# Decoder layer on one core: fewer idle products around the routing, the last quad's scaling shared out, the last output stored by tile

## The chip, the core and the metric

The kernel runs on one core of one Trainium2 chip. A core has TensorE (PE, matrix products; PEld is its weight loading), VectorE (DVE), ScalarE (ACT), GpSimd (POOL) and SyncE (SP, which here only issues DMAs), each with an instruction stream of its own; they meet through semaphores. The metric is the device time of one execution in microseconds; lower is better. A profiled execution records every instruction, the DMA packets and the clock that TensorE was granted: 1.00 is 2.4 GHz, 0.50 is 1.2 GHz.

## What is computed

One decoder layer over x of 256 x 8 x 256 (2048 tokens of width 256), in float32. The three sublayers, each on a layer-normed input and with a residual:

```python
x = x + attn(layernorm(x), W_qkvb, W_o, ln_g, ln_b)     # fast-weight memory, 16 heads of 64, then a layer norm
x = x + xattn(layernorm(x), ctx_768, Wq, Wk, Wv, Wout, bout)   # softmax attention, 8 heads of 128
x = x + ffn(layernorm(x), router_w, w1, w2)             # 8 experts, top 1, capacity 256

def ffn(x, router_w, w1, w2):                           # E = 8, C = 256, F = 1024
    probs = softmax(x_flat @ router_w);  expert_idx = argmax(probs);  gate = probs[expert_idx]
    pos = running count of earlier tokens with the same expert;  keep = pos < C
    expert_in[expert_idx, pos] += x_flat * keep
    hidden = gelu(expert_in @ w1[e]);  expert_out = hidden @ w2[e]
    return expert_out[expert_idx, pos] * gate * keep
```

## The kernel before

Three Python blocks run one after another; the last two matter here. `cross_block` does the cross attention in 128 slots (8 heads x 16 tiles of 128 tokens) and behind the last slot drains: output projection, norm, routing and the scatter of the rows to the experts' DRAM buffer `expert_in`. `expert_block` then runs the 8 experts. Between blocks all engines meet at a barrier (line 802 closes `cross_block`).

Every product is made from split operands: a tile is written as a high part (`HI`, ScalarE's copy, rounded to float32r) and a low part (`LO`, the difference, by VectorE or GpSimd), and three products (`PARTS`) stand for one. A transpose or a plain float32 product shows as two records in the trace.

**The drain.** The 16 tiles go in four quads of four. The table `ROUTING` gives for each step and quad the slot behind the last one at which each engine does it; an engine's own stream has the order of the code within a slot. For quad `q`:

- `row_transposes` and `row_logits` (TensorE, lines 1566 and 1577), with `copy_zt` of ScalarE (1731) between them; the logits of a product have 8 columns. They lie in `rp[q]`, banks of the tile `xa_S` or `xa_mxp`.
- `choose` (VectorE, 1396 to 1409): row maximum, one-hot `oh`, running sums `pre`. For quad 3 it is followed by `deviations_of_rows` (1385 to 1388), whose last instruction, the shifts, raises `rstd_rows`.
- `positions` (TensorE, 1585 and 1586), then `place_rows` (VectorE, 1413 to 1419): slots `sloti`, and at its end the reciprocal of the gate, which waits for `expd` and raises `gated`.
- `scale_rows`: the normed row is written to columns 0:D of the tile `ex_z`. GpSimd does it for quads 0 and 1, ScalarE (1723) for quads 2 and 3. `row_exp` (ScalarE, 1737) sums the exponentials for the gate and raises `expd`.
- `scatter` (GpSimd, 1207): four indirect DMAs, one per tile. After the last one GpSimd raises `sent`.

`keep_busy(n)` (1591) issues n products of the identity with itself into a bank that nobody reads. There are 7 behind the logits of quads 2 and 3, 7 behind the last positions, 7 each after the two parts of `e_hi` (ScalarE's high parts of the first expert's weights, 1746), 7 after `sent` and 7 after the first `e_lo` (VectorE's low parts, 1423). `expert_block` begins with 10 more (2002). "The third quad" is q = 2, "the fourth" q = 3.

**The experts.** Each row of `expert_in` has 514 floats: 256 of the normed row, 256 of the residual (`X1`), the gate and the token number. Expert e uses buffers i = e % 2. TensorE transposes the rows (1973), makes `H` in 48 products (1984), transposes the next expert's rows, and makes the output `Yp[i]` in 48 products (1996), with the hidden index f outside and the two row tiles k inside. ScalarE applies GELU and splits; VectorE makes the low parts of the hidden rows (1910), of `x` (1902) and of `w2` (1896), and the output (1920); GpSimd makes those of `w1` (1870) and scatters the output to DRAM (1882), one indirect DMA per tile. SyncE loads the weights and rows two experts ahead. ScalarE's first work in the block is the high part of expert 1's `w1` (1933), ahead of the split of expert 0's rows (1946).

The two loads of rows for experts 0 and 1 are issued by SyncE at 1146, after all scatters have landed.

## Time and profile before

| | |
|---|---|
| median of 3 runs | 1388.83 us (1387.59 to 1389.63) |
| the profiled execution's own time | 1392.71 us |
| its span, first to last instruction | 1390.9 us |
| mean granted clock of TensorE | 0.995 |
| TensorE busy | 1336.2 us, 96% |
| VectorE, ScalarE, GpSimd busy | 1115.6, 897.1, 869.0 us |
| the routing's drain behind the last slot, to the barrier | about 1217 to 1285 us |
| the eight experts | 1285 us to the end |

Times inside the trace are microseconds from the start of the span. A row of the timeline gives the start, the time from the first start to the last end of a merged run of instructions, the engine, the line, the operation with output and input tiles, how many, and in brackets the idle time ahead of it with what ended it ("issue" where nothing that the profile shows was waited for). The profiled execution is one, and 3.9 us longer than the median of the others, so differences are taken inside it and then set against the median.

### The profile page before, as it was taken

The page shows a single profiled execution, that of the slowest core. Times are in us where ns is not written, and L with a number is a line of the kernel's source. Part 1 is how long each engine was busy: PE and PEld are TensorE (multiplying, and loading weights), DVE is VectorE, ACT ScalarE, POOL GpSimd, SP SyncE. Part 2 cuts the span into 40 slices and gives each one's busy share as a digit, 9 for nine tenths or more (in the row PEclk, how much of TensorE's full clock was granted, in tenths as well). Part 3 has the DMA queues.
Part 4 walks back from the last instruction along what each step waited for, and adds up shares of the span by engine and source line. Part 5 has one row for each costly group of instructions (what it writes and reads, how often), then busy time and mean ns, then how long its engine had stood idle before and what let it go on. Part 6 is the DMA issues. An engine that isn't in the chain of part 4 may idle for free. (4 is left out here: it accounts for less than half of the span.)

```text
span 1390.9 us, 20769 instructions
## 1 busy us (share of the span) xinstructions
PE 1336.2 (96%) x7378; PEld 1100.8 (79%) x7378; DVE 1115.6 (80%) x1722; ACT 897.1 (64%) x1317; POOL 869.0 (62%) x532
## 2 busy tenths in 40 slices
PE   5999999999999999999999999999999999997997
PEld 4788888897887777777777777777777777776997
DVE  6799998957614888998989889898998989985554
ACT  4544434144555778777778878778777777665774
POOL 2211011122422599989989989989989989773553
PEclk9999999999999999999999999999999999998999
DMA  6502014135664898878888878878878878786572
GB/s 222 88 3 69 1 38 121 33 92 190 227 210 172 218 228 212 218 189 209 218 181 216 216 192 207 205 194 213 211 190 214 210 171 217 164 223 245 196 241 72
DMA packets 171970, 241.22 MB, mean 173 GB/s; under 512 B 34035, under 2 KB 77429, under 8 KB 171872
## 3 DMA queue, kind: packets, MB, share of 16 engines
q1 hardware_dynamic: 154640, 208.11, 59.4%
q10 hardware_dynamic: 15184, 25.96, 5.5%
q0 software_dynamic: 2048, 5.90, 1.1%
q8 instruction: 55, 0.90, 0.3%
q14 instruction: 43, 0.35, 0.1%
HBM read 64.79 MB, written 41.32 MB: 76 GB/s over the span
## 5 line engine op out<-in xcount | busy, mean ns | idle before, releaser
L1197 POOL TENSOR_TENSOR xa_pT<-xa_moved,xa_pT 128x1024 fp32r<-128x1024 f32 x246 | 586.1, 2406 | 32.1 <-ACT xa_pT L1699 29.0
L1526 PE MATMUL xa_S<-xa_kT,xa_qT 128*128 128x512 f32 x1536 | 395.0, 406 | 11.0 <-ACT xa_probs L1705 9.5
L1705 ACT ACTIVATE xa_probs<-xa_S,xa_mx_nb_rinv 128x1024 f32<-128x1024 f32 x256 | 286.1, 1118 | 171.1 <-DVE xa_mx_nb_rinv L1317 171.0
L1543 PE MATMUL xa_O<-xa_pT,xa_v 128*128 128x512 f32 x1536 | 373.8, 392 | 1.0 <-DVE xa_pT L1370 1.0
L1526 PEld LDWEIGHTS xa_S<-xa_kT,xa_qT 128*128 128x128 f32 x1536 | 283.9, 188 | 98.5 <-ACT xa_probs L1705 38.1
L1543 PEld LDWEIGHTS xa_O<-xa_pT,xa_v 128*128 128x128 f32 x1536 | 288.1, 188 | 65.8 <-DVE xa_pT L1370 1.4
L1327 DVE STREAM_TRANSPOSE xa_tq<-xa_probs 128x1024 f32<-128x1024 f32 x256 | 316.7, 1237 | 13.2 <-ACT xa_probs L1705 5.5
L1699 ACT ACTIVATE xa_pT<-xa_moved 128x1024 fp32r<-128x1024 f32 x254 | 253.8, 1050 | 0.7 <-DMA xa_moved<-xa_tq 0.5
L1312 DVE TENSOR_REDUCE xa_mx_nb_rinv<-xa_S 128x1 f32<-128x1024 f32 x128 | 155.5, 1215 | 76.6 <-PE xa_S L1526 74.3
L1314 DVE TENSOR_REDUCE xa_mxp<-xa_S 128x1 f32<-128x1024 f32 x128 | 157.5, 1230 | 16.5 <-PE xa_S L1526 16.5
L497 PE MATMUL fw_pp<-fw_hT,fw_wqk 128*128 128x512 f32 x384 | 97.8, 404 | 7.2 <-DVE fw_hT L637 4.4
L353 POOL COPY fw_DR<-fw_tmp 128x6 f32<-128x6 f32 (+1 forms) x80 | 15.8, 198 | 140.0 <-DVE fw_tmp L662 140.0
L497 PEld LDWEIGHTS fw_pp<-fw_hT,fw_wqk 128*128 128x128 f32 x384 | 70.8, 191 | 24.5 <-DVE fw_F L647 3.8
L411 ACT ACTIVATE fw_ebuf<-fw_pp 128x1024 f32<-128x1024 f32 x32 | 32.8, 1025 | 80.8 <-PE fw_pp L497 78.8
L1192 POOL TENSOR_TENSOR xa_qT<-xa_chunk,xa_qT 128x512 fp32r<-128x512 f32 x31 | 40.3, 1301 | 50.7 <-ACT xa_qT L1689 50.7
L666 DVE TENSOR_REDUCE fw_DR<-fw_tmp 128x48 f32<-128x384 f32 (+1 forms) x80 | 71.1, 929 | 0.0
L526 PEld LDWEIGHTS fw_gr<-fw_F 64*128 64x128 f32 x1024 | 59.6, 188 | 11.3 <-issue 11.3
L1649 ACT ACTIVATE ci_outs<-xa_Y 128x512 f32<-128x512 f32 x64 | 38.1, 599 | 46.0 <-PE xa_Y L1479 43.0
L1555 PE MATMUL xa_Y<-xa_wout,xa_oT 128*128 128x256 f32 x256 | 65.4, 379 | 1.6 <-ACT xa_oT L1713 1.2
L526 PE MATMUL fw_gr<-fw_F 64*128 64x65 f32 x1024 | 64.1, 275 | 0.0
L662 DVE TENSOR_TENSOR fw_tmp<-fw_gr,fw_gmask 128x390 f32<-128x390 f32 (+1 forms) x80 | 43.4, 583 | 23.6 <-PE fw_gr L526 23.6
L573 PE MATMUL fw_gr<-fw_wo,fw_oT 128*128 128x256 f32 x256 | 55.8, 380 | 1.4 <-ACT fw_oT L457 1.4
(235 smaller groups left out, 1785.9 us busy)
## 6 DMA issues: line engine op xcount, KB each, us to landing
xa_moved<-xa_tq SPq DMA_DIRECT2D x508, 256.0 KB, 4.6
heads_k<-ci_outs SPq DMA_DIRECT2D x32, 256.0 KB, 2.1
heads_v<-ci_outs SPq DMA_DIRECT2D x32, 256.0 KB, 2.3
heads_q<-ci_outs SPq DMA_DIRECT2D x32, 256.0 KB, 2.4
xa_chunk<-heads_v ACTq DMA_DIRECT2D x32, 256.0 KB, 3.6
ex_w1s<-in_L_ffn_w_dram SPq DMA_DIRECT2D x8, 1024.0 KB, 6.7
ex_w2s<-in_L_ffn_w_dram SPq DMA_DIRECT2D x8, 1024.0 KB, 9.5
xa_chunk<-heads_q ACTq DMA_DIRECT2D x31, 256.0 KB, 3.6
```

The lines of the kernel that those rows point to most:

```text
L497: last = pe.matmul(pp[:, m % 2, kind], wqk[a][:, kind, c, 2 * hp:2 * hp + 2], hT[b][:, c, cols], start=(n == 0), stop=(n == len(parts) - 1))
L526: last = pe.matmul(gr[:, r, g % 2, (k - a) * GCOL:(k - a + 1) * GCOL], F_[d, hp % 2, k, 0:2 * BLK], F_[d, hp % 2, k, BLK:BLK + GCOL], star ...
L666: dve.reduce_sum(DR[:, hg, a:b, h + r, 0:T], tmp[:, r, 0:b - a, 0:BLK].rearrange("p k (b t) -> p k t b", t=T), AX).then_inc(reduced, 1)
L1197: pool.tensor_tensor(quadrants(pT[LO], r), unit_moved(r), quadrants(pT[HI], r).bitcast(F32), ALU.subtract).then_inc(lo_ready, 1)
L1312: dve.reduce_max(mx[:, s % 2:s % 2 + 1], S[:, 0:2].rearrange("p a b -> p (a b)"), AX).then_inc(mx_ready, 1)
L1314: dve.reduce_max(mxp[:, s % 2:s % 2 + 1], S[:, 2:4].rearrange("p a b -> p (a b)"), AX) \
L1327: dve.transpose(tq[:, g % 2, :, u * JT // 2:(u + 1) * JT // 2, m].rearrange("p b j n -> p j b n"), probs[:, unit % RING].rearrange("p (j b ...
L1526: last = pe.matmul(S[:, k], qT[a][:, i // GT % 2, q], kT[b][h % 2][:, k * 512:(k + 1) * 512], start=(n == 0), stop=(n == 2))
L1543: last = pe.matmul(O[:], v[a][:, j * P:(j + 1) * P], pT[b][:, r % PRING, k], start=(j == 0 and n == 0), stop=(j == JT - 1 and n == 2))
L1555: last = pe.matmul(Y[k][:, m], oT[:, t * P:(t + 1) * P], woh[:], start=True, stop=True)
L1699: act.activation(quadrants(pT[HI], r), unit_moved(r), ACT.Copy).then_inc(hi_ready, 1)
L1705: act.activation(probs[:, unit % RING], S[:, 2 * u:2 * u + 2].rearrange("p a b -> p (a b)"), ACT.Exp, bias=nb[:, s % 2:s % 2 + 1], scale=S ...
```

## The change

Line numbers of the changed kernel are up to 31 higher. It has seven edits:

1. TensorE: no idle products behind the logits of quad 2. Behind those of quad 3 there are 3 in place of 7, into bank 3 of `xa_S`, with a wait for `gated` at 2 (that bank held the positions of quad 1).
2. TensorE: 4 in place of 7 idle products after the first `e_lo`, and 2 in place of 10 at the start of `expert_block`.
3. Quad 3: the first two of its tiles are scaled by VectorE in `place_rows`, ahead of the gate's reciprocal. ScalarE makes the exponentials first and then scales the other two. GpSimd waits for ScalarE's scaling only ahead of the third scatter.
4. VectorE: the low part of expert 0's `w2` moves from the end of `cross_block` to `expert_block`, behind the split of expert 0's rows.
5. GpSimd: its low part of expert 1's `w1` waits for that.
6. SyncE: expert 0's rows are loaded in two transfers, the 256 columns to be transposed first, then the other 258; VectorE waits for the second (`rest_in`) ahead of its first expert.
7. The last expert's output: k outside and f inside, each tile in its own bank (`Yp[k]`), finished, written by VectorE and scattered by GpSimd one by one.

```diff
             ins = [xe[i * CAP:(i + 1) * CAP].rearrange("(k p) d -> p k d", p=P) for i in range(2)]
+            sp.dma_start(xn[0][:, :, 0:D], ins[0][:, :, 0:D]).then_inc(x_in_experts[0], 16)
+            sp.dma_start(xn[0][:, :, D:ROW], ins[0][:, :, D:ROW]).then_inc(rest_in, 16)
+            sp.dma_start(xn[1][:], ins[1]).then_inc(x_in_experts[1], 16)
...
-                else:
-                    pool.wait_ge(last_scaled, q - 1)
+                elif q == 2:
+                    pool.wait_ge(last_scaled, 1)
                 for i in range(4 * q, 4 * q + 4):
+                    if i == TILES - 2:
+                        pool.wait_ge(last_scaled, 2)
...
+                if q == QUADS - 1:
+                    dve.wait_ge(rstd_rows, q + 1)
+                    for i in range(4 * q, 4 * q + 2):
+                        dve.tensor_scalar(rows[:, place_of(i), 0:D], rows[:, place_of(i), X1:X1 + D], rs[:, i, 0:1],
+                                          rrstd[:, i:i + 1], ALU.subtract, ALU.mult)
                 dve.wait_ge(expd, q + 1)
                 dve.reciprocal(rows[:, quad_rows(q), GATE], gate[:, quad(q)]).then_inc(gated, 1)
...
             expert_low(0, w1p, w1s)
-            expert_low(1, w2p, w2s)
...
                     row_logits(q)
-                    if q >= QUADS - 2:
-                        keep_busy(7)
+                    if q == QUADS - 1:
+                        pe.wait_ge(gated, 2)
+                        keep_busy(3, S[:, 3, 0:P])
...
             pe.wait_ge(e_lo, 1)
-            keep_busy(7)
+            keep_busy(4)
...
                     if q >= 2:
                         table(0, ACT.Exp)
+                    if q == 2:
                         scale_rows(q)
                 for q in due("exp", s):
                     row_exp(q)
+                    if q == QUADS - 1:
+                        scale_rows(q)
...
+            pool.wait_ge(w2_lo, 1)
             split_low(1, 1)
...
                 for k in range(CT):
+                    if not more:
+                        pool.wait_ge(y_ready, 2 + e + 1 + k)
...
+                if not more:
+                    for k in range(CT):
+                        dve.wait_ge(y_mm, 2 + e + 1 + k)
+                        dve.scalar_tensor_tensor(yb[i][:, k], Yp[k][:, k], xn[i][:, k, GATE:GATE + 1],
+                                                 xn[i][:, k, X1:X1 + D], ALU.mult, ALU.add).then_inc(y_ready, 1)
+                    return
...
-            dve.sem_inc(w2_lo, 1)
             split_x(0, 0)
+            dve.tensor_tensor(w2p[0][LO][:], w2s[0][:], w2p[0][HI][:].bitcast(F32), ALU.subtract).then_inc(w2_lo, 1)
+            dve.wait_ge(rest_in, 16)
...
+                if not more:
+                    for k in range(CT):
+                        for f in range(FC):
+                            if k == 0 and f % 2 == 0:
+                                pe.wait_ge(hid_lo, e * HU + f // 2 + 1)
+                            for n, (a, b) in enumerate(PARTS):
+                                last = pe.matmul(Yp[k][:, k], hid[i][a][:, f, k * P:(k + 1) * P], w2p[i][b][:, f],
+                                                 start=(f == 0 and n == 0), stop=(f == FC - 1 and n == 2))
+                        last.then_inc(y_mm, 1)
+                    return
...
-            for _ in range(10):
+            for _ in range(2):
                 pe.matmul(Yp[1][:, 0, 0:P], ident[:], ident[:], start=True, stop=True)
```

How the order on the engines changes, at three places. ScalarE at quad 3, from the square root to the first expert's weights, before:

```order
L1742 ACTIVATE ex_unused<-stats 128x1
L1723 ACTIVATE ex_z<-ex_z,ex_shift,ex_rstd 128x256 [waits ex_rstd_rows]
L1723 ACTIVATE ex_z<-ex_z,ex_shift,ex_rstd 128x256 x3
L1737 ACTIVATE ex_spent,ex_gate<-ex_ex,ex_rstd 128x8 [waits ex_rstd_rows,ex_shifted]
L1737 ACTIVATE ex_spent,ex_gate<-ex_ex,ex_rstd 128x8 x3
```

and now:

```order
L1750 ACTIVATE ex_unused<-stats 128x1
L1745 ACTIVATE ex_spent,ex_gate<-ex_ex,ex_rstd 128x8 [waits ex_rstd_rows,ex_shifted]
L1745 ACTIVATE ex_spent,ex_gate<-ex_ex,ex_rstd 128x8 x3
L1731 ACTIVATE ex_z<-ex_z,ex_shift,ex_rstd 128x256 [waits ex_rstd_rows]
L1731 ACTIVATE ex_z<-ex_z,ex_shift,ex_rstd 128x256
```

The exponentials stand ahead of the scaling, and two of four scalings are gone.

VectorE from the slots of quad 3 to its first instructions of `expert_block` (`ex_w1s`, `ex_w2s` are the weights as loaded, `ex_w1p`, `ex_w2p` their parts), before:

```order
L1416 SCALAR_TENSOR_TENSOR ex_sloti<-ex_over,ex_slot 128x4 [waits ex_rt]
L1419 RECIPROCAL ex_z<-ex_gate 128x4 [waits ex_expd]
L1423 TENSOR_TENSOR ex_w1p_3550<-ex_w1s_3545,ex_w1p_3549 128x2048 [waits ex_e_hi,ex_sent]
L1423 TENSOR_TENSOR ex_w2p_3554<-ex_w2s_3547,ex_w2p_3553 128x2048 [waits ex_e_hi]
L802 UNCONDITIONAL_BRANCH
L1892 UNCONDITIONAL_BRANCH [waits barrier_Pool_Activation_PE_DVE_SP_release]
L1902 TENSOR_TENSOR ex_xT<-ex_tp,ex_xT 128x256 [waits ex_xT_hi] x2
```

and now:

```order
L1419 SCALAR_TENSOR_TENSOR ex_sloti<-ex_over,ex_slot 128x4 [waits ex_rt]
L1424 TENSOR_SCALAR ex_z<-ex_z,stats,ex_rstd 128x256 [waits ex_rstd_rows]
L1424 TENSOR_SCALAR ex_z<-ex_z,stats,ex_rstd 128x256
L1427 RECIPROCAL ex_z<-ex_gate 128x4 [waits ex_expd]
L1431 TENSOR_TENSOR ex_w1p_3550<-ex_w1s_3545,ex_w1p_3549 128x2048 [waits ex_e_hi,ex_sent]
L802 UNCONDITIONAL_BRANCH
L1905 UNCONDITIONAL_BRANCH [waits barrier_Pool_Activation_PE_DVE_SP_release]
L1915 TENSOR_TENSOR ex_xT<-ex_tp,ex_xT 128x256 [waits ex_xT_hi] x2
L1945 TENSOR_TENSOR ex_w2p_3554<-ex_w2s_3547,ex_w2p_3553 128x2048
```

The low part of `w2` is behind the barrier and behind the split of `x`, and two scalings stand ahead of the reciprocal.

TensorE from the logits of quad 3 to the first expert's transposes, before:

```order
L1577 MATMUL xa_S<-ex_rw,ex_zt 128x8 x3
L1591 MATMUL xa_Y<-ident 128x128 x7
L1585 MATMUL xa_S<-ex_oh,ex_before 128x32 [waits ex_oh_ready]
...
L1591 MATMUL xa_Y<-ident 128x128 [waits ex_e_lo]
L1591 MATMUL xa_Y<-ident 128x128 x6
...
L2002 MATMUL ex_Y<-ident 128x128 x10
L1973 MATMUL ex_tp<-ident,ex_xn_3557 128x128 [waits ex_x_in0]
```

and now:

```order
L1584 MATMUL xa_S<-ex_rw,ex_zt 128x8 x3
L1598 MATMUL xa_S<-ident 128x128 [waits ex_gated]
L1598 MATMUL xa_S<-ident 128x128 x2
L1592 MATMUL xa_S<-ex_oh,ex_before 128x32 [waits ex_oh_ready]
...
L1598 MATMUL xa_Y<-ident 128x128 [waits ex_e_lo]
L1598 MATMUL xa_Y<-ident 128x128 x3
...
L2032 MATMUL ex_Y<-ident 128x128 x2
L1993 MATMUL ex_tp<-ident,ex_xn_3557 128x128 [waits ex_x_in0]
```

The positions stand behind three idle products and no longer behind seven, and the first expert's transposes behind two and no longer ten.

## Rows read from the trace of the kernel before

**Rows 1.** The chain of waits: start us, us, what ran.
```profile
1288.86 6.02 PE ex_H L1984 x48
...
1378.05 5.76 PE ex_Y L1996 x48
...
1383.84 0.48 DVE ex_yb L1920
```

**Rows 2.** Timeline at the third quad: start us, us, engine, line, operation, xcount.
```profile
1251.48 1.81 PE L1591 MATMUL xa_Y<-ident 128*128 128x128 f32 x14
...
1252.53 2.33 DVE L1370 TENSOR_TENSOR xa_pT<-xa_last,xa_pT 128x1024 fp32r<-128x1024 f32 x2
...
1253.78 3.06 PE L1543 MATMUL xa_O<-xa_pT,xa_v 128*128 128x512 f32 x12 [0.49 <-DVE xa_pT L1370]
```

**Rows 3.** Timeline, fourth quad, from its logits to its first scatter.
```profile
1267.38 3.33 PE L1591 MATMUL xa_Y<-ident 128*128 128x128 f32 x14
...
1268.69 0.57 DVE L1404 TENSOR_TENSOR ex_pre<-ex_pre,ex_oh 128x8 f32<-128x8 f32 x3
...
1270.77 2.08 ACT L1723 ACTIVATE ex_z<-ex_z,ex_shift,ex_rstd 128x256 f32<-128x256 f32 x4 [2.13 <-DVE ex_shift L1388]
...
1271.44 0.19 DVE L1413 TENSOR_TENSOR ex_oh<-xa_S,ex_oh 128x32 f32<-128x32 f32 x1 [0.71 <-PE xa_S L1586]
...
1272.09 0.16 DVE L1416 SCALAR_TENSOR_TENSOR ex_sloti<-ex_over,ex_slot 128x4 int32<-128x4 f32 x1
...
1273.88 1.89 ACT L1746 ACTIVATE ex_w1p<-ex_w1s 128x2048 fp32r<-128x2048 f32 x1
...
1274.01 0.18 DVE L1419 RECIPROCAL ex_z<-ex_gate 128x4 f32<-128x4 f32 x1 [1.76 <-ACT ex_spent L1737]
...
1274.99 0.97 POOL L1207 DMA_INDIRECT expert_in<-ex_z,ex_sloti  x1 [11.17 <-DVE ex_z L1419]
```

**Rows 4.** Line 1302, VectorE's scaling of rows earlier on: ns min/median/max.
```profile
L1302 DVE TENSOR_SCALAR ci_z<-hall,ci_mv,ci_rstd x16: 399/405/411, 365.9 to 370.8; 128x256 f32<-128x256 f32 x16
```

**Rows 5.** Timeline from the last scatter to the first expert.
```profile
1275.83 8.30 PE L1591 MATMUL xa_Y<-ident 128*128 128x128 f32 x56 [2.48 <-ACT ex_w1p L1746]
...
1278.83 0.97 POOL L1207 DMA_INDIRECT expert_in<-ex_z,ex_sloti  x1 [0.30 <-issue]
...
1279.95 2.29 DVE L1423 TENSOR_TENSOR ex_w1p<-ex_w1s,ex_w1p 128x2048 fp32r<-128x2048 f32 x1 [5.76 <-issue]
...
1281.40 0.90 SPq L1146 DMA_DIRECT2D ex_xn<-expert_in  x2
...
1282.16 2.28 DVE L1423 TENSOR_TENSOR ex_w2p<-ex_w2s,ex_w2p 128x2048 fp32r<-128x2048 f32 x1
...
1284.89 1.91 ACT L1933 ACTIVATE ex_w1p<-ex_w1s 128x2048 fp32r<-128x2048 f32 x1 [5.80 <-SPq L1854]
...
1284.91 2.47 PE L2002 MATMUL ex_Y<-ident 128*128 128x128 f32 x20 [0.79 <-PEq L802]
...
1287.64 0.66 ACT L1946 ACTIVATE ex_xT<-ex_tp 128x256 fp32r<-128x256 f32 x2 [0.83 <-PE ex_tp L1973]
```

**Rows 6.** DMA view of 1280 to 1290, GB/s in 40 slices of 0.25 us.
```profile
GB/s 0 206 280 107 0 0 0 0 0 66 90 148 288 370 362 395 403 362 395 395 403 387 99 82 0 147 213 0 98 180 328 393 410 410 393 459 410 430 336 373
```

**Rows 7.** Timeline of the last expert: VectorE's last piece, GpSimd's last scatter.
```profile
1379.33 0.69 DVE L1910 TENSOR_TENSOR ex_hid<-ex_H,ex_hid 128x512 fp32r<-128x512 f32 x1 [0.73 <-ACT ex_hid L1954]
...
1386.87 0.97 POOL L1882 DMA_INDIRECT out_dram<-ex_yb,ex_to  x1 [0.30 <-issue]
```

**Rows 8.** Windows: stretch, its us, PE busy (count), granted clock, DMA share, GB/s.
```profile
24.90:27.70 2.80, 0.08 (x1) 1.00 0.00 0
...
1265.20:1271.70 6.50, 6.05 (x28) 0.50 0.53 196
...
1273.40:1275.20 1.80, 0.00 (x0) 1.00 0.00 0
...
1275.50:1278.60 3.10, 2.77 (x13) 0.50 0.38 147
```

More of the change, by code:

```diff
@@ L783, in cross_block @@
 def cross_block(nc, x, ln_g, ln_b, bout, w_q, w_out, r_w, w1, w2, out, wst, wkv, cnat, ident, hall, stats, qd, kd, vd, xe,
-                w1s, w2s, w1p, w2p, xn, x_in_experts):
+                w1s, w2s, w1p, w2p, xn, x_in_experts, rest_in):
     with ExitStack() as ctx:
@@ L1144, in _ @@
             sp.wait_ge(scattered, 16 * TILES)
-            for i in range(2):
-                sp.dma_start(xn[i][:], xe[i * CAP:(i + 1) * CAP].rearrange("(k p) d -> p k d", p=P)) \
-                    .then_inc(x_in_experts[i], 16)
+            ins = [xe[i * CAP:(i + 1) * CAP].rearrange("(k p) d -> p k d", p=P) for i in range(2)]
+            sp.dma_start(xn[0][:, :, 0:D], ins[0][:, :, 0:D]).then_inc(x_in_experts[0], 16)
+            sp.dma_start(xn[0][:, :, D:ROW], ins[0][:, :, D:ROW]).then_inc(rest_in, 16)
+            sp.dma_start(xn[1][:], ins[1]).then_inc(x_in_experts[1], 16)
             for i in range(2):
@@ L1586, in positions, with keep_busy @@
                 pe.matmul(rp[q], ones[:], pre[:, quad(q)], start=False, stop=True).then_inc(pos_mm, 1)
-            def keep_busy(n):
+            def keep_busy(n, bank=Y[1][:, 0, 0:P]):
                 for _ in range(n):
-                    pe.matmul(Y[1][:, 0, 0:P], ident[:], ident[:], start=True, stop=True)
+                    pe.matmul(bank, ident[:], ident[:], start=True, stop=True)
             for s in range(END):
@@ L1721, in scale_rows @@
                 act.wait_ge(rstd_rows, q + 1)
-                for i in range(4 * q, 4 * q + 4):
+                for i in range(4 * q + (2 if q == QUADS - 1 else 0), 4 * q + 4):
                     last = act.activation(rows[:, place_of(i), 0:D], rows[:, place_of(i), X1:X1 + D], ACT.Identity,
@@ L1789, in _, with expert_block @@
             table(1, ACT.Gelu_apprx_tanh)
-def expert_block(nc, w1, w2, out, ident, xe, w1s, w2s, w1p, w2p, xn, x_in):
+def expert_block(nc, w1, w2, out, ident, xe, w1s, w2s, w1p, w2p, xn, x_in, rest_in):
     with ExitStack() as ctx:
@@ L1989, in expert @@
                 pe.wait_ge(w2_lo, e + 1)
-                pe.wait_ge(y_ready, e + 1)
+                pe.wait_ge(y_ready, e + 1 if more else e + 2)
+                if not more:
[8 more added lines that the diff above has]
+                    return
                 for f in range(FC):
@@ L2031, in decoder_kernel @@
         x_in = [ctx.enter_context(nc.semaphore(f"ex_x_in{i}")) for i in range(2)]
+        rest_in = ctx.enter_context(nc.semaphore("ex_rest_in"))
         cross_block(nc, x, ln_g, ln_b, b_out, w_q, w_out, router_w, w1, w2, out, wst, wkv, cnat, ident, hall, stats, qd, kd, vd, xe,
-                    w1s, w2s, w1p, w2p, xn, x_in)
-        expert_block(nc, w1, w2, out, ident, xe, w1s, w2s, w1p, w2p, xn, x_in)
+                    w1s, w2s, w1p, w2p, xn, x_in, rest_in)
+        expert_block(nc, w1, w2, out, ident, xe, w1s, w2s, w1p, w2p, xn, x_in, rest_in)
 _INS = ['x', 'ctx_768', 'L0_attn_W_qkvb', 'L0_attn_W_o', 'L0_attn_ln_g', 'L0_attn_ln_b', 'L0_xattn_Wq', 'L0_xattn_Wk',
```

## The prediction

> **What bounds the kernel now.** I read the chain of waits first. Its last piece is TensorE from one end to the other: from 1288.86 the experts' products run back to back, 48 of them in 6.02 or 5.76 us a half [rows 1]. So a later start or an earlier start of the first expert passes through to the end unchanged, and so does the tail behind the last product. Nothing that the change does inside the six middle experts can matter. What is to be read is three places: the drain of the routing (rows of quads 2 and 3, up to the scatter), the seam between the two blocks, and the tail. In each the question is which engine's wait ends last. Then I read the granted clock at those places, since the change takes away TensorE's idle products, which only keep that engine busy.
>
> **Fourth quad, up to its first scatter.** Today TensorE's seven idle products behind the logits run from 1267.38 for 3.33 us, to 1270.71, at half clock; the one-hot sums that the positions need are ready at 1268.69 + 0.57 = 1269.26 [rows 3]. So the positions stand about 1.2 us behind idle work. Three products take 3/7 of 3.33 = 1.4 us and end at 1268.8, ahead of the sums. The new wait on the second gate is long met. But VectorE is not free for the slots until it has made the shifts, which release ScalarE at 1270.77. So the first slot instruction moves only from 1271.44 to about 1270.8, and the slots are done 0.7 us earlier, at 1272.25 - 0.7 = 1271.6.
>
> Then the two new scalings on VectorE. The trace has none at this place; the same operation and shape took 0.405 us earlier [rows 4], so two cost 0.8 us and end at 1272.4. ScalarE, which scaled four tiles in 2.08 us before it could start the exponentials, now starts these at 1270.77. They lasted from 1272.85 to about 1273.9 before [rows 3], so 1.1 to 1.2 us; they now end at 1272.0. VectorE is later, and the reciprocal of the gates runs at 1272.4 in place of 1274.01: **1.6 us** earlier. If VectorE's scalings were free it would be 2.0, if they took twice that, 0.8. GpSimd's first scatter follows 1.0 us after the reciprocal's start as today (1274.01 to 1274.99), and the four of them stay 1.28 apart. ScalarE's two remaining tiles end at 1273.1; the third scatter that waits for them would not start before 1275.9, so that wait costs nothing, with 2.8 us of cover.
>
> **The seam.** GpSimd's `sent` moves from 1279.9 to 1278.3. VectorE's first low part, 2.29 us, ends at 1280.6. The second, 2.28 us, held the block until 1284.44 [rows 5] and now runs in the next block. What is late next is TensorE. Its idle products start when ScalarE has split `w1`: 1.89 us, now from about 1273.0, so at 1274.9 and not at 1275.83. There are 25 products, 50 records, where 28 stood. At half clock a record is 3.33/14 = 0.238 us; the clock is low until about 1278.7 today [rows 5, 8], and if that stays, 16 records are done by then. The rest of the 8.30 us group gives 44 records in 5.0 us, 0.115 each; 34 more take 3.9 us and end at 1282.6. The barrier takes 0.45 us behind the last engine today (1284.44 to 1284.89). The block then opens at 1283.05, **1.85 us** earlier. Bounds: VectorE alone would allow 1282.0 (2.9 us); with the clock low 3 us longer the products end at 1284.2 and the gain is 0.2.
>
> In the new block TensorE has 2 idle products for 10: 0.5 us for 2.47, a saving of 2.0. Only part of it counts. ScalarE's first work there is the split of the second expert's `w1`, 1.91 us, and the transposed rows come behind it in ScalarE's order. Today it is done at 1286.80 and waits until 1287.64 for TensorE [rows 5]. So of the 2.0 us only that wait of **0.84 us** is won, and ScalarE is late next, with TensorE idle for about 2.0 us ahead of it.
>
> VectorE's second low part now stands behind the split of `x`. It starts 3.1 us into the block and ends at 5.4; its first low part of the hidden rows is due at about 6.1, and TensorE wants `w2` at 3.2 + 6.0 + 0.4 = 9.6. Cover 0.7 us and 4.2 us. GpSimd's split of the second `w1` waits for it and ends at about 10, where expert 1 starts at 15. SyncE's load of the third `w2` is queued behind the same wait, 3 us later than now, and its reader comes a whole expert later. All that is hidden.
>
> **First expert's rows in two transfers.** SyncE issued both loads from 1281.40 [rows 5]. Summing the 0.25 us slices [rows 6], 262 KB (the half that the transposes need) had moved by 1283.55 and the whole 526 KB by 1284.25, thus 2.15 and 2.85 us after the issue. With the issue at 1279.8 that is 1281.9 or 1282.6; TensorE asks at 1283.6. The split wins **nothing**, since even the whole load is there a microsecond before. The extra issue costs SyncE 0.4 us ahead of the second expert's rows, needed 10 us later.
>
> **The tail.** Today both tiles of the last output are finished by the same product. Afterwards the first tile's output and scatter run under the second tile's 24 products (2.9 us). What drops out behind the last product is one VectorE operation, 0.44 to 0.48 us [rows 1], and one scatter with its gap, 0.97 + 0.30 us [rows 7]: **1.7 us**. Against it: the first tile uses up the hidden rows twice as fast. Its fourth pair is wanted at 1378.05 + 3 x 0.72 = 1380.21, and VectorE delivers that at 1379.33 + 0.69 = 1380.02 [rows 1, 7]. The cover is 0.2 us; a stall above 0.1 would surprise me. The landing behind the last scatter stays.
>
> **Third quad.** The seven products there ran from 1251.48 to 1253.29, and the next real products wait for VectorE until 1253.78 [rows 2]. Taking them out moves nothing directly: VectorE's low part of the last unit decides.
>
> The sum without any effect of the clock: 1.85 + 0.84 + 1.7 = **4.4 us** (the 1.6 us at the scatter is inside the 1.85).
>
> **The clock.** The change opens two idle stretches of TensorE: 2.2 us in the third quad (1251.6 to 1253.78) behind thin 8-column products, and 2.0 us between the first expert's transposes and its first product. Between 1273.4 and 1275.2 the engine was idle, and by 1275.5 the clock was at half, 1.2 GHz for 2.4, for the next 3.1 us and more. But at 24.9 to 27.7 it was idle for 2.8 us and stayed at 1.00 [rows 8]. The two rows bound the cost: nothing, or a low stretch. The short low stretch has 3.1 us; where TensorE is the bound that loses 1.55 us. The longer one, 6.5 us, loses 3.2. I take one short stretch over both places, **+1.5 us**: the expert's start is all TensorE, so there a fall counts in full, and the drain has waits on other engines in it. The page "TensorE: Matmul & The Clock Gate" of the Trainium skill (Part 1, What's actually happening) says that the default state is the throttled one and that activity releases it. It speaks against taking idle products away; by it alone the price would be that of a fall at both places, by the early row it would be none.
>
> Total: 4.4 - 1.5 = 2.9 us. The profiled execution took 1392.71 (span 1390.9), so its own sum is 1389.8. It lies 3.9 us above the median of the runs, 1388.83, and the forecast for the median is **1385.9**.
>
> **Rivals.** (B) No fall: the idle stretch at 24.9 speaks for it. 1388.8 - 4.4 = 1384.4. (C) A fall at both places, 3.1 us of loss: 1387.5. For it: the products in front of both stretches are thin or idle ones, as before the fall at 1275. Against: the third quad's second half waits on ScalarE and VectorE, which hide some. (D) The change doesn't do at the seam what it says: the 25 idle products run at half clock for longer, TensorE holds the barrier, and the block opens as late as now. Then 0.84 + 1.7 less one fall give 1388.8 - 1.0 = 1387.8. For it: they started at half clock today too. (E) The other side: TensorE stays low for the long kind of stretch (6.5 us) after the third quad and again at the first expert, at its first 48 products. That costs 6.4 us, 2.0 more than is won: 1390.8. It decides from 8.8 us of TensorE-bound work at half clock on; against it, dense products follow in both places.
>
> **How the numbers follow.** Forecast (one fall) 0.38, its own range 1385.1 to 1386.7; B 0.27; C 0.20; D 0.09; E 0.06. A measurement of this kernel tells 0.2% (2.8 us) from no change, so faster means under 1386.05. That takes all of B and somewhat over half of the forecast: 0.51. Slower is E: 0.06. The rest, 0.43, is within. The range must leave out at most 0.2: from 1383.8 (B with VectorE's bound at the seam in part) to 1388.2 (C and D with their margins); E and the edges stay outside.
>
> **What would show it.** Right: the reciprocal of the last gates about 1.6 us sooner after the fourth quad's logits; the block opening with TensorE, not VectorE, as its last engine; ScalarE's split of `x` starting directly behind its split of `w1`; one scatter behind the last product; a granted clock of 0.50 at one of the two new idle stretches. Wrong: the clock at 1.00 throughout or low at both; ScalarE idle ahead of the split of `x` (then the load of `x` or TensorE is late, and the two transfers matter); a wait of TensorE inside the last expert's first tile; the reciprocal held by the exponentials.

## The result and the profile after

| | median of the runs | ratio to before, 95% interval |
|---|---|---|
| before | 1389.07 us (1387.59 to 1390.96, 10 runs) | |
| changed | 1385.93 us (1383.78 to 1389.23, 10 runs) | 0.9978 [0.997, 0.9985] |

The change makes the kernel 3.1 us faster, and the median is the predicted one. Measured again later, on another chip, it was 1387.17 us against 1389.2, ratio 0.9984 [0.9975, 0.9993]. So the gain is 2 to 3 us, and the first number flatters the prediction a little (the second interval runs from 0.0007 to 0.0025, 1.0 to 3.5 us). How it comes about is not quite how it was predicted.

The profiled execution took 1389.23 us (span 1387.5), again 3.3 above its median. The timeline from the third quad to the first expert answers to [rows 2, 3, 5]:

```profile
1251.62 1.84 PE L1584 MATMUL xa_mxp<-ex_rw,ex_zt 128*128 128x8 f32 x16
...
1255.61 5.49 PE L1550 MATMUL xa_O<-xa_pT,xa_v 128*128 128x512 f32 x12 [2.15 <-DVE xa_pT L1373]
...
1265.63 1.91 PE L1584 MATMUL xa_S<-ex_rw,ex_zt 128*128 128x8 f32 x16
...
1267.39 0.92 PE L1598 MATMUL xa_S<-ident 128*128 128x128 f32 x6
...
1269.38 0.64 PE L1592 MATMUL xa_S<-ex_oh,ex_before 128*128 128x32 f32 x2 [1.07 <-DVEq L1408]
...
1271.28 0.16 DVE L1419 SCALAR_TENSOR_TENSOR ex_sloti<-ex_over,ex_slot 128x4 int32<-128x4 f32 x1
1271.36 0.73 DVE L1424 TENSOR_SCALAR ex_z<-ex_z,stats,ex_rstd 128x256 f32<-128x256 f32 x2
...
1272.10 0.18 DVE L1427 RECIPROCAL ex_z<-ex_gate 128x4 f32<-128x4 f32 x1
1272.96 1.89 ACT L1754 ACTIVATE ex_w1p<-ex_w1s 128x2048 fp32r<-128x2048 f32 x1
1273.08 0.97 POOL L1210 DMA_INDIRECT expert_in<-ex_z,ex_sloti  x1 [4.80 <-DVE ex_z L1427]
...
1274.90 7.54 PE L1598 MATMUL xa_Y<-ident 128*128 128x128 f32 x50 [1.31 <-ACT ex_w1p L1754]
...
1278.04 2.29 DVE L1431 TENSOR_TENSOR ex_w1p<-ex_w1s,ex_w1p 128x2048 fp32r<-128x2048 f32 x1 [5.75 <-POOL ex_nobody L1248]
1280.33 0.38 SPq L1146 DMA_DIRECT2D ex_xn<-expert_in  x1
...
1282.87 1.91 ACT L1953 ACTIVATE ex_w1p<-ex_w1s 128x2048 fp32r<-128x2048 f32 x1 [4.71 <-SPq L1865]
...
1284.69 0.64 ACT L1966 ACTIVATE ex_xT<-ex_tp 128x256 fp32r<-128x256 f32 x2
...
1285.90 3.29 PE L2004 MATMUL ex_H<-ex_xT,ex_w1p 128*128 128x256 f32 x15 [1.89 <-DVE ex_xT L1915]
```

The last engine before the barrier is now TensorE (1274.90 + 7.54 = 1282.44); VectorE is done at 1280.33. In the new block ScalarE's two splits run back to back and TensorE is idle for 1.89 us in front of the first expert. The first row of the weighted sums (line 1550) shows the price: 5.49 us where they took 3.06 [rows 2].

The windows of the changed kernel, as in [rows 8], here with every engine (us, busy time and count of PE, PEld, DVE, ACT and POOL, granted clock, DMA share, GB/s):

```profile
1254.80:1261.40 6.60, 5.79 (x16) 4.64 (x16) 3.77 (x13) 4.17 (x15) 4.07 (x4) 0.50 1.07 378
...
1268.40:1278.40 10.00, 7.71 (x34) 7.42 (x35) 3.68 (x21) 8.36 (x16) 4.01 (x5) 0.50 0.33 125
1278.60:1285.30 6.70, 4.96 (x43) 4.57 (x41) 1.95 (x2) 2.43 (x3) 0.00 (x0) 1.00 0.56 176
1285.50:1288.70 3.20, 2.80 (x13) 2.81 (x14) 2.54 (x3) 0.00 (x0) 0.57 (x1) 0.50 0.77 282
```

The clock is at half in the third quad (6.6 us of it in the first row), through 10 us of the drain behind the fourth logits, and for the first 13 products of the first expert.

The end, from the chain of waits, answers to [rows 1, 7]:

```profile
1376.31 5.90 PE ex_Y L2017 x48
1382.20 0.03 issue
1382.23 0.49 DVE ex_yb L1935
...
1383.51 0.97 POOL out_dram L1895
```

Behind the last product there is one output and one scatter: 2.28 us to the end of GpSimd, where it was 1386.87 + 0.97 - 1383.82 = 4.02.

### The profile page after: what moved, and what is told of

The parts are those of the page before. It is cut to its first block and busy times, and to the rows that moved or that the text cites. A ratio compares the mean times of both kernels' runs of the same rounds, so it can differ in the third digit from the quotient of the medians.

```text
span 1387.5 us, 20682 instructions
## 1 busy us (share of the span) xinstructions
PE 1336.3 (96%) x7334; PEld 1100.2 (79%) x7334; DVE 1116.3 (80%) x1724; ACT 895.8 (65%) x1315; POOL 869.0 (63%) x532
## 5 line engine op out<-in xcount | busy, mean ns | idle before, releaser
L1198 POOL TENSOR_TENSOR xa_pT<-xa_moved,xa_pT 128x1024 fp32r<-128x1024 f32 x246 | 586.1, 2405 | 32.3 <-ACT xa_pT L1707 29.1
L353 POOL COPY fw_DR<-fw_tmp 128x6 f32<-128x6 f32 (+1 forms) x80 | 15.7, 197 | 141.9 <-DVE fw_tmp L662 141.9
```

What stands on the lines that cost most here:

```text
L1198: pool.tensor_tensor(quadrants(pT[LO], r), unit_moved(r), quadrants(pT[HI], r).bitcast(F32), ALU.subtract).then_inc(lo_ready, 1)
```

## Where each execution stands

Two profiled executions can't be subtracted blindly here, so I put all of them on one scale: us behind the start of the third quad's logits (line 1584; 1577 before), which nothing in the change touches. "Opens" is the start of ScalarE's `w1` split, "H" the start of the first expert's products and how long its 48 took. "Half clock" is how many us the granted clock was at 0.50 (from the windows view, good to 0.2 us): in the third quad, from the fourth quad to the barrier, and behind the barrier.

| kernel | 4th logits end | opens | H, its us | half clock, us | median us |
|---|---|---|---|---|---|
| before | 17.7 | 35.1 | 39.1, 6.02 | 0, 10.2, 0 | 1389.1 |
| e4: before, tail by tile | 13.5 | 30.8 | 34.8, 6.02 | 0, 3.4, 0 | 1387.84 |
| e3: before, no cover of quad 2 | 15.0 | 32.4 | 36.3, 6.01 | 3.4, 3.4, 0 | 1391.37 |
| changed | 15.9 | 31.3 | 34.3, 7.24 | 6.8, 10.2, 3.4 | 1385.93 |
| e12: changed, again | 15.9 | 31.0 | 34.0, 6.02 | 6.8, 10.2, 0 | 1387.17 |
| e1: with cover of quad 2 | 13.5 | 29.1 | 32.1, 7.42 | 0, 10.2, 3.4 | 1385.85 |
| e2: with both covers | 13.5 | 29.2 | 32.2, 6.02 | 0, 10.2, 0 | 1384.66 |
| e5: e2, one transfer | 13.5 | 28.0 | 31.8, 6.00 | 0, 3.4, 0 | 1384.80 |
| e6: e2, low part of `w2` back | 13.8 | 29.3 | 32.3, 6.01 | 0, 6.8, 0 | 1385.49 |
| e7: e2, scaling back | 13.5 | 29.8 | 32.9, 6.02 | 0, 10.2, 0 | 1385.58 |
| e8: e2, faster seam | 13.5 | 27.6 | 30.6, 6.02 | 0, 0, 0 | 1383.29 |
| e9: e8, one transfer | 13.5 | 27.7 | 33.1, 6.00 | 0, 0, 3.4 | 1385.49 |
| e10: e8, low part of `w2` back | 13.5 | 28.9 | 33.0, 6.00 | 0, 0, 3.2 | 1386.02 |
| e11: no cover at all | 15.1 | 29.1 | 32.2, 7.46 | 3.4, then 20.4 across the barrier | 1386.69 |

Behind the first expert's 48 products nothing differs but the tail: from their end to the end of the span it is 94.3 to 94.4 us in all twelve profiles with the new tail and 96.0 in the two with the old one, though H starts anywhere from 1281.2 to 1288.9 us.

The first row stands out. In the profiled execution of before the drain ran 4.2 us longer than in e4, whose code is the same up to there. ScalarE's copies of the fourth quad's transposes started 2.0 and 2.6 us behind those; in e4, e3, e2 and the changed kernel they follow at once. Before, then e4 (timeline):

```profile
1260.20 0.66 PE L1566 MATMUL xa_S<-ident,ex_z 128*128 128x128 f32 x4 [0.68 <-DVE ex_z L1348]
...
1262.85 0.60 ACT L1731 ACTIVATE ex_zt<-xa_S 128x512 f32<-128x512 f32 x1 [5.38 <-PE xa_S L1566]
```

```profile
1260.34 0.66 PE L1566 MATMUL xa_S<-ident,ex_z 128*128 128x128 f32 x4 [0.19 <-DVE ex_z L1348]
...
1261.03 0.60 ACT L1731 ACTIVATE ex_zt<-xa_S 128x512 f32<-128x512 f32 x1 [2.93 <-PE xa_S L1566]
```

Of the 4.2 us, 3.4 are there when the second copy starts, and 0.8 more come from the clock, which fell there at 1265.0, so that the last eight records of the logits took 1.87 us. That accounts for the 3.9 us by which that execution lay above the median. Why the two copies came late in it stays open. What follows compares with e4.

## Experiments

**Covers.** e1 puts the seven idle products back behind the logits of quad 2; e2 adds seven behind the first expert's transposes; e3 takes those of quad 2 out of the kernel before.

e1 and e2, and the second piece e2 alone:

```diff
                     row_logits(q)
+                    if q == QUADS - 2:
+                        keep_busy(7)
...
             transpose_x(0, 16)
+            for _ in range(7):
+                pe.matmul(Yp[1][:, 0, 0:P], ident[:], ident[:], start=True, stop=True)
```

e3:

```diff
                     row_logits(q)
-                    if q >= QUADS - 2:
+                    if q == QUADS - 1:
                         keep_busy(7)
```

> The changed kernel with one part undone: seven idle products stand again behind the third quad's logits. My theory: without them TensorE's clock falls at the last unit's twelve products (5.49 us in place of 3.06 in the changed kernel's trace), so here these take 3.1 us at a granted clock of 1.00, and the kernel gains about 1 us on the changed one: 1385 against 1385.9. Rival 1: the drain waits on ScalarE and VectorE there and the fall is hidden: within 0.3 us of the changed kernel. Rival 2: the idle products themselves hold TensorE's later signals back (in the trace of the kernel before, ScalarE's copies of the fourth quad start 2.0 and 2.6 us behind the transposes they copy, in the changed kernel's 0.0): then the late copies come back and this kernel is 1 us or more slower than the changed one, about 1387.

> The changed kernel with the seven idle products behind the third quad's logits put back, and seven more behind the first expert's transposes, in the 1.9 us in which TensorE waits there for the split of the rows. My theory: no clock fall at either place, the first expert's first 48 products take 5.7 to 6.0 us and not 7.24, and the time is 1384.4 (the sum of the prediction without any fall). Rival 1 (a fall costs nothing, since something else is late): 1385.9 as the changed kernel. Rival 2 (the seven products at the expert's start end after the rows are split and delay the experts): up to 0.5 us slower than the changed kernel.

> The kernel before with one part of the change alone: no idle products behind the third quad's logits. My theory: the clock falls at the last unit's products in most executions and the kernel is slower than before by about 1 us, 1390. Rival 1 (hidden): 1389.0, no change. Rival 2 (the products hold later signals back): faster than before by 1 to 2 us, 1387.5, with ScalarE's copies of the fourth quad right behind the transposes.

Measured: e1 1385.85 us, ratio 0.9976 [0.9965, 0.9988]; e2 1384.66, 0.9966 [0.9954, 0.9978]; e3 1391.37, 1.0015 [1.0006, 1.0024], all against 1389.16. So the third quad's idle products carry 2.2 us in the kernel before, twice what was expected, with an interval that does not reach 1. In e1 the third quad is clean (3.02 us), as was expected, but its median is not 1 us below the changed kernel's first one: 1385.85 for 1385.93. Against the second one, 1387.17, it is 1.3 us below. Its profile has a fall at the expert's start, as the changed kernel's first one had:

```profile
1266.20:1276.20 10.00, 8.55 (x38) 8.25 (x39) 3.81 (x17) 7.54 (x16) 4.01 (x5) 0.50 0.51 182
1283.30:1286.50 3.20, 3.20 (x15) 3.20 (x16) 2.05 (x1) 0.33 (x1) 1.06 (x1) 0.51 0.63 237
```

With both covers, e2's 48 products take 6.02 us, and what is left of low clock is in the drain:

```profile
1265.80:1275.80 10.00, 8.63 (x39) 8.34 (x40) 3.86 (x16) 7.46 (x15) 4.00 (x5) 0.51 0.55 199
1276.00:1282.70 6.70, 5.95 (x52) 5.59 (x50) 1.60 (x4) 2.46 (x3) 0.00 (x0) 1.00 0.71 200
1282.80:1288.70 5.90, 5.90 (x50) 5.90 (x51) 3.56 (x4) 3.54 (x6) 3.76 (x1) 1.00 0.71 245
```

The e2 total, 4.5 us below before, is near the sum that the prediction made without any clock (4.4). Term by term, e2's trace against e4's and the old tail gives 17.3 - 15.7 = 1.7 from the fourth logits' end to the opening, 3.98 - 3.02 = 1.0 from there to H, and 96.0 - 94.4 = 1.6 at the tail: 4.3.

**The tail alone** (e4: the edits of lines 1895, 1935 and 2017 in the kernel before; nothing else).

```diff
+                if not more:
+                    for k in range(CT):
+                        for f in range(FC):
...
+                        last.then_inc(y_mm, 1)
+                    return
```

> The kernel before with one part of the change alone: the last expert's output tile by tile. My theory: one VectorE operation and one scatter leave the end, 1.7 us less 0.1 of waiting inside the first tile: 1387.4 against 1389.1, and behind the last product 5.3 us in place of 7.1. Rival (the first tile's scatter or its landing delays the second, or the twice as fast use of the hidden rows stalls TensorE): 0.5 us or less is won, 1388.6.

Measured: 1387.84 us, 0.9991 [0.9982, 1.0], 1.3 us, with an interval that reaches 1, so that the traces carry this term. Its chain of waits ends as that of the changed kernel does:

```profile
1374.42 5.90 PE ex_Y L2004 x48
...
1380.34 0.49 DVE ex_yb L1923
...
1381.62 0.97 POOL out_dram L1883
```

The 48 products take 5.90 us for 5.76, and 1.74 us drop out behind them: 1.6 by the trace.

**Parts of the new seam, each undone in e2.** e5 loads the first rows in one transfer; e6 puts the low part of `w2` back ahead of the barrier; e7 lets ScalarE scale all four tiles of quad 3 ahead of the exponentials, and VectorE none.

e5:

```diff
-            sp.dma_start(xn[0][:, :, 0:D], ins[0][:, :, 0:D]).then_inc(x_in_experts[0], 16)
-            sp.dma_start(xn[0][:, :, D:ROW], ins[0][:, :, D:ROW]).then_inc(rest_in, 16)
+            sp.dma_start(xn[0][:], ins[0]).then_inc(x_in_experts[0], 16)
...
-            dve.wait_ge(rest_in, 16)
```

e6:

```diff
             expert_low(0, w1p, w1s)
+            expert_low(1, w2p, w2s)
...
-            pool.wait_ge(w2_lo, 1)
...
-            dve.tensor_tensor(w2p[0][LO][:], w2s[0][:], w2p[0][HI][:].bitcast(F32), ALU.subtract).then_inc(w2_lo, 1)
```

e7:

```diff
-                if q == QUADS - 1:
-                    dve.wait_ge(rstd_rows, q + 1)
-                    for i in range(4 * q, 4 * q + 2):
...
             def scale_rows(q):
                 act.wait_ge(rstd_rows, q + 1)
-                for i in range(4 * q + (2 if q == QUADS - 1 else 0), 4 * q + 4):
+                for i in range(4 * q, 4 * q + 4):
```

> The kernel with both covers (e2), with expert 0's rows again in one transfer. My theory: the first expert's transposes wait for the barrier, not for the rows, so the same time as e2, 1384.6, within 0.3 us. Rival (the whole load lands behind the block's start): 0.5 to 1 us slower.

> The kernel with both covers (e2), with VectorE's low part of expert 0's w2 back at the end of the attention block and GpSimd's wait for it gone. In the trace of e2 VectorE ends the block at 1276.8 and TensorE's idle products at 1279.3. My theory: TensorE holds the barrier, so 2.3 us more of VectorE end at 1279.1, still ahead: no change, 1384.6, at most 0.3 us slower. Rival (the move is what opens the block earlier): 1.5 to 2 us slower, 1386.5.

> The kernel with both covers (e2), with the fourth quad's rows scaled by ScalarE alone and ahead of the exponentials, as before. The last gates' reciprocal should come 1.8 us later. My theory: since TensorE's products start with ScalarE's split of w1, which moves by only about 0.9 us, the block opens 0.9 us later, and the kernel is 0.9 us slower than e2: 1385.5. Rival (the scatter is the bound): the whole 1.8 us, 1386.4. Rival 2 (idle products hide all of it): 1384.6.

Measured against 1389.49: e5 1384.8, 0.9966 [0.9952, 0.9979]; e6 1385.49, 0.9973 [0.9961, 0.9984]; e7 1385.58, 0.9975 [0.9965, 0.9985]. The medians of e5, e6 and e7 lie 0.1, 0.8 and 0.9 us above e2's, and the intervals can't tell any of them from e2. The traces say more. In e7 the reciprocal comes 6.5 us behind the end of the fourth quad's logits, in e2 4.6. So the new order and the sharing together, which e7 undoes both, are worth 1.9 us at the scatter; 16.3 - 15.7 = 0.7 of it reaches the opening. In e6 VectorE, and not TensorE as was expected, ends the block (1279.96 for 1278.97), yet H stands only 0.1 us later on the scale, in a profile whose clock was low for 6.8 us where e2's was for 10.2. e5 shows something that its median hides:

```profile
1280.17 0.68 PE L2032 MATMUL ex_Y<-ident 128*128 128x128 f32 x4 [0.52 <-PEq L802]
1281.98 0.66 PE L1993 MATMUL ex_tp<-ident,ex_xn 128*128 128x128 f32 x4 [1.12 <-DMA ex_xn<-expert_in]
```

The transposes wait 1.12 us for the rows, and from the opening to H it is 3.80 us, 3.02 in e2: 0.8 us gets through. It doesn't show on the scale, since the clock was low for only 3.4 us in this drain and the block opened 1.2 us sooner than e2's. That may be chance: nothing that e5 changes lies ahead of that stretch.

**A faster seam.** In the changed kernel and in e2 TensorE holds the barrier, and half clock is a large part of why: it ends 1.9 to 2.5 us behind VectorE's low part of `w1` in the profiles with 10.2 us of half clock (changed, e12, e1, e2) and 1.2 us behind it in e5 and e6, with the same 25 idle products. e8 spends more of them where TensorE is idle anyway and fewer where they stand in the way: in the order of the diff, behind the fourth logits, behind the last positions, after each part of `e_hi`, after `sent`, after `e_lo`.

```diff
-                        keep_busy(3, S[:, 3, 0:P])
+                        keep_busy(7, S[:, 3, 0:P])
...
-            keep_busy(7)
+            keep_busy(18)
...
-                keep_busy(7)
+                keep_busy(6)
...
-            keep_busy(7)
+            keep_busy(6)
...
-            keep_busy(4)
+            keep_busy(2)
```

> The kernel with both covers (e2), with the idle products set anew: 7 and not 3 behind the fourth quad's logits, 18 and not 7 behind its positions, then 6, 6, 6 and 2 in place of 7, 7, 7 and 4. TensorE should be done with them when VectorE is done with its low part. My theory: the clock stays at 1.00 through the drain, the block opens 0.45 us behind VectorE, 2.0 us earlier than in e2, and the time is 1382.8. Rival (rows not there, or a clock fall at the seam takes it back): 1384 or more.

Measured: 1383.29 us, 0.996 [0.9946, 0.9973], the fastest kernel here, 6.2 us below before. The clock holds, and TensorE ends at 1277.63, only 0.8 us behind VectorE (1276.87). Two things changed at once, the clock and the count (20 products for 25 behind ScalarE's split of `w1`), and no run parts them:

```profile
1263.90:1278.10 14.20, 11.86 (x96) 10.91 (x95) 6.31 (x24) 9.39 (x18) 4.73 (x6) 1.00 0.53 192
```

```profile
1266.40 4.26 PE L1598 MATMUL xa_Y<-ident 128*128 128x128 f32 x36
...
1276.92 0.71 PE L1598 MATMUL xa_Y<-ident 128*128 128x128 f32 x4 [0.72 <-DVE ex_w1p L1431]
...
1278.16 1.91 ACT L1955 ACTIVATE ex_w1p<-ex_w1s 128x2048 fp32r<-128x2048 f32 x1 [3.44 <-SPq L1867]
```

**Parts undone in the faster seam, and the changed kernel again.** e9 is e5's edit and e10 e6's, both in e8; e11 is the changed kernel without any idle products in the drain; e12 is the changed kernel itself.

e11:

```diff
-                        keep_busy(3, S[:, 3, 0:P])
...
-            keep_busy(7)
...
-                keep_busy(7)
...
-            keep_busy(7)
...
-            keep_busy(4)
```

> The fast seam (e8) with the first expert's rows loaded in one transfer again. In e8 the block opens at about 1278.2 and TensorE asks for x at once; SyncE's load is issued when the last scatter has landed, and the whole load needs 2.85 us, the half 2.15. Theory 'the load is late now': the transposes wait for x, the first product starts 0.5 to 0.9 us later than in e8, median 1383.8 to 1384.2. Rival 'the split of w1 on ScalarE (1.9 us) covers it': transposes late by less than that, no change, 1383.3. Rival from the one-transfer run before (e5, same as e2): ScalarE's w1 split ends later than the transposes do in either case, so 1383.3.

> The fast seam (e8) with VectorE's low part of w2 back in the routing block. Theory 'VectorE is the bound once TensorE is out of the way': 2.28 us more on VectorE ahead of the barrier (it ended at 1276.9 in e8, TensorE at 1277.6), so the block opens about 1.5 to 1.8 us later and the median is 1384.8 to 1385.1. Rival 'still TensorE': no change, 1383.3. Against e2 the same edit cost 0.8 us.

> The changed kernel with the idle products taken out behind the fourth quad's logits, its positions and in the seam too (none left in the drain). Leaves no part of the result out. Theory 'idle products pay through the clock at the expert's start only': the barrier goes with VectorE, block opens 2 to 2.5 us earlier than in the changed kernel, but the positions and the first expert run at half clock for up to a long low stretch: 5 us of loss at most, so 1384 to 1389, most likely 1386.5. Rival 'the engine recovers by itself as soon as real products come': 1383.5. Profile: granted clock 0.50 from about 1266 into the first expert.

> The changed kernel once more, for a second profile beside the others on one chip. If its first profile (three low stretches, 1389.2) was one of its slow ends, this one shows a span of 1383 to 1385 and a fall in at most two places; if the falls belong to the kernel, the drain is low for about 10 us again and the expert's start falls too. Median 1385.9 as before.

Measured against 1389.2: e9 1385.49, 0.9973 [0.9964, 0.9983]; e10 1386.02, 0.9974 [0.9965, 0.9984]; e11 1386.69, 0.9982 [0.9973, 0.9991]; e12 1387.17, 0.9984 [0.9975, 0.9993], 1.3 us above what was expected. e9 and e10 are 2.2 and 2.7 us above e8, each more than every expectation (e8 was measured on another chip, and the intervals of the ratios overlap). The traces say where the surplus can come from. In e9 TensorE waits for the rows, the clock falls, and the seven covering products run at half clock in the way of the expert:

```profile
1276.97 0.38 SPq L1146 DMA_DIRECT2D ex_xn<-expert_in  x1
...
1280.77 1.11 PE L1993 MATMUL ex_tp<-ident,ex_xn 128*128 128x128 f32 x4 [1.13 <-DMA ex_xn<-expert_in]
...
1281.67 2.94 PE L2035 MATMUL ex_Y<-ident 128*128 128x128 f32 x14
...
1284.36 6.00 PE L2004 MATMUL ex_H<-ex_xT,ex_w1p 128*128 128x256 f32 x48
```

From the block's opening to H it is 1284.36 - 1278.94 = 5.4 us, against 3.0 in e8. This profiled execution was 1.0 us above e9's median, so not every execution need have the fall. e10 has the same thing from the other side: VectorE keeps TensorE waiting 1.91 us at the barrier, the block opens 1.3 us later on the common scale (28.9 for 27.6), then the clock falls and H comes 4.1 us behind:

```profile
1276.45 2.29 DVE L1431 TENSOR_TENSOR ex_w2p<-ex_w2s,ex_w2p 128x2048 fp32r<-128x2048 f32 x1
...
1279.20 0.85 PE L2034 MATMUL ex_Y<-ident 128*128 128x128 f32 x4 [1.91 <-PEq L802]
...
1280.70 2.82 PE L2037 MATMUL ex_Y<-ident 128*128 128x128 f32 x14
```

e11 is no slower than the changed kernel measured beside it. Its clock is low from 1265.6 well into the first expert:

```profile
1265.60:1279.40 13.80, 1.03 (x4) 0.93 (x4) 6.14 (x24) 8.98 (x17) 4.32 (x6) 0.50 0.45 165
1279.50:1285.80 6.30, 5.34 (x23) 4.94 (x24) 2.96 (x3) 2.80 (x4) 1.09 (x1) 0.50 0.89 295
```

The block opens 1.9 to 2.1 us sooner on the scale, about 0.8 of it from the third quad's milder fall, and the expert's first products, 7.46 us, give 1.44 back. So the changed kernel's 35 idle products from the fourth logits on buy nothing that these runs can tell: at half clock they delay about as much as they keep up.

With no idle product in the way the barrier still doesn't go with VectorE, which ends at 1275.87 + 2.29 = 1278.16. SyncE issues its third load of rows until 1278.75, and the block opens at 1279.45:

```profile
1275.87 2.29 DVE L1431 TENSOR_TENSOR ex_w1p<-ex_w1s,ex_w1p 128x2048 fp32r<-128x2048 f32 x1 [5.75 <-POOL ex_nobody L1248]
...
1278.28 0.47 SPq L1148 DMA_DIRECT2D ex_xn<-expert_in  x1
```

In e8 that issue ends at 1277.46, 0.2 us ahead of TensorE. The third issue is the one that the split transfer adds, so in the faster seam it is nearly on the path itself.

e12's profile has two of the first one's falls again and not the third:

```profile
1254.00:1260.60 6.60, 5.58 (x16) 4.42 (x16) 3.98 (x13) 4.19 (x15) 4.08 (x4) 0.52 1.06 393
1267.60:1277.70 10.10, 8.09 (x38) 7.50 (x37) 3.75 (x22) 8.56 (x16) 4.00 (x5) 0.51 0.32 119
...
1285.10:1291.00 5.90, 5.90 (x49) 5.90 (x50) 3.57 (x4) 3.54 (x6) 3.71 (x1) 1.00 0.86 272
```

## Why the prediction came out as it did, step by step

- **TensorE is the path at the end:** right. The constant 94.3 to 94.4 us behind the first 48 products shows it: whatever moves the start of H moves the end by the same amount. On the common scale, start of H, plus what its 48 products take above 6.02, plus 1352.3 to 1353.2, gives the median of every kernel here that has the new tail but one. Only the first profile of the changed kernel lies off (35.5 on the scale and 1385.93), since it was the slowest of its ten executions.
- **Fourth quad, the positions 1.2 us behind idle work:** wrong, read off an unusual execution. In e4 the seven products run at full clock (1.81 us), end at 1265.58, and the positions start at 1265.76, when VectorE is ready. The 0.7 us for the slots is not there to win.
- **The reciprocal 1.6 us sooner:** 1.9 (6.5 us behind the logits' end in e4, 4.6 in the changed kernel). It comes from the new order on ScalarE and the sharing of the scaling together; e7 undoes both, and no run parts them. VectorE is the later of the two, as predicted: two scalings took 0.73 us where 0.8 was written, and the reciprocal follows at once.
- **The block 1.85 us sooner, held by TensorE:** right in mechanism and size. From the fourth logits' end it opens 15.3 and 15.1 us later in the two profiles, 17.3 in e4: 2.0 and 2.2. In e1 and e2, with the third quad clean, it is 15.7, a gain of 1.7. The products ended at 1282.44; 1282.6 was predicted. One figure of that sum is short: 12 records at half clock up to 1278.7 leave 44 for 8.30 - 12 x 0.238 = 5.4 us and not 5.0, which would have given 1282.9. That the absolute times agree is luck in part: the late signals of before and the third quad's fall after, plus a later start of the whole drain, put the fourth logits' end at 1267.5 in both.
- **First block work, 0.84 us, then ScalarE late, TensorE idle 2.0:** right, a little low. 3.0 us from opening to H where it was 3.98, so 0.95, and 1.89 idle.
- **Two transfers win nothing, the whole load is there a microsecond before:** the reason is wrong, and whether the nothing holds for this kernel is not shown. In e9 the one load was waited for until 1280.77, 3.8 us after its issue, and in e5 as long; the first half lands 2.7 us after its own in the changed kernel and in e8 (DMA issues). 2.85 was worked out by counting all bytes from the issue on, but the second expert's load is issued 0.4 us behind and moves at the same time, so a part of those bytes was not the first expert's; that this is the whole of the missing microsecond was not tried. With 3.8 us the rows would have come at 1280.33 + 3.8 = 1284.1 in the changed kernel, 0.7 us behind the start of its transposes at 1283.41; ScalarE's `w1` split, up to 1284.78, would have hidden that (an estimate from these rows). In e5 the wait was 1.12 us, and 0.8 got through, part of it by the seven covering products of e2, which stand behind the transposes. In the faster seam the split transfer is worth some 2 us (e9 against e8: 2.2 by the medians, 1.8 by the ratios), the fall of the clock behind the wait included.
- **The tail, 1.7 us:** 1.6 by the traces (96.0 for 94.4), 1.3 by the medians. The stall in the first tile, over 0.1 was to surprise, is 0.14 by length of the group; no wait is recorded in it.
- **Third quad 0 directly:** true of the waits, since the weighted sums start 4.0 us behind the logits in both. All its cost is clock.
- **The clock, one short fall over two places, +1.5:** the term that was mis-sized. The third quad fell in all four profiles without idle products there, for 6.8 us in the two of the changed kernel (the weighted sums take 5.49 - 3.06 = 2.4 us longer) and for 3.4 us in e3 and e11 (1.5), and in none of the ten with them. The expert's start fell in one of the changed kernel's two, for 1.2 us; in that profile both new idle stretches were low, which the prediction names as a sign of being wrong. Against e2, which has neither fall, the changed kernel is 1.3 us slower by the first medians and 2.5 by the second.

  The granted clock of each execution says how common this is. Its mean is 0.994 over the changed kernel's ten executions and 0.992 over its second eleven, against 0.9965 over the 31 of before beside them; a share of f at half clock lowers the mean by f/2, so these are about 17, 22 and 10 us at half clock. The prediction had 3.1 us more than before, and these give 7 to 12 more (an estimate from the clocks, good to a few us). The slowest of the ten has 0.990 and the fastest 0.997.

  Of rival E the first half happens regularly, of C both places in one profile. The page "TensorE: Matmul & The Clock Gate" of the Trainium skill (Part 1, What's actually happening) says that the throttled state is the default and activity releases it. Behind missing products or a wait the traces of e3, e9, e10 and e11 agree with it; e5's first expert, with a wait of 1.12 us, and e12's, with 1.88 us idle, stayed at full clock. It deserved more weight than the one early row at 1.00.

  That row was one outcome of two: behind the same idle stretch, in code that no kernel here changes, the clock fell in 6 of the 14 profiles and stayed in 8. It stayed in that of before and fell in that of the changed kernel (windows, before and then changed):

```profile
29.40:32.60 3.20, 3.20 (x36) 2.62 (x35) 0.04 (x1) 2.02 (x4) 3.20 (x4) 1.00 1.05 272
```

```profile
29.40:32.60 3.20, 3.20 (x14) 2.18 (x13) 0.00 (x0) 0.84 (x3) 3.20 (x4) 0.50 1.05 261
```

The sum without clock, 4.4 us, was good to 0.1 us by e2's median and trace. The clock term, 1.5, is 1 us short against the second measurement (a gain of 2.0 us for 2.9). So the first median's agreement with the forecast to 0.1 us is luck in part.

## What to carry to other kernels

Idle products are a budget, and their place decides: in e8, where most stand where TensorE waits anyway, they delayed little (TensorE ends 0.8 us behind VectorE) and the clock stayed at 2.4 GHz; in the changed kernel, ahead of the barrier at half clock, they became the barrier. Take them out one place at a time, look at the granted clock in the stretch behind the gap, in more than one profile, and when a seam gets shorter measure the hidden parts again, since a split transfer that no median showed in the slower seam was worth some 2 us in the faster. Before a sum is built on one execution, compare its stages with a second profile of the same code.

## What was unexpected of the hardware

- A stretch at half clock can last long under load, and its length varies for the same code. With three products in place of seven behind the fourth logits the drain fell in all seven profiles: for 10.2 us in the changed kernel (twice), e1, e2 and e7, though TensorE was busy for 7.7 to 8.6 of 10 us where it was read (changed, e12, e1, e2), for 6.8 in e6 and for 3.4 in e5. With seven there and eighteen behind the positions (e8, e9, e10) it never fell ahead of the barrier. With seven and seven, in the kernel before, e3 and e4, it fell for 10.2 (in two stretches), 3.4 and 3.4 us.
- A wait of 1.1 us for a transfer (e9) was followed by half clock for the 14 records behind it, 2.94 us for 1.73. In e5 the same wait of 1.12 us was not. What tells the two apart is open.
- In the profiled execution of before two copies of ScalarE started 2.0 and 2.6 us behind the products that they wait for; nothing in its trace explains it.
